# First and last states turned by VectorE blocks and a DRAM round trip instead of TensorE transposes

**Trace summary.** One profiled execution on the slowest core, in us unless ns is written; L12 is line 12 of the kernel. 1 busy time (PEld: TensorE's weight loads), 2 busy tenths in 40 slices (PEclk: granted clock), 3 DMA queues, 4 the chain that ended last, 5 costly groups with the idle time before them and its releaser, 6 DMA issues.

```text
span 997.7 us, 12070 instructions
## 1 busy us (share of the span) xinstructions
PE 979.1 (98%) x4325; PEld 789.9 (79%) x4325; DVE 671.3 (67%) x1164; ACT 491.7 (49%) x812; POOL 28.9 (3%) x42
## 2 busy tenths in 40 slices
PE   7999999999999999999999999999999999999997
PEld 5788887888878888788887888878888788878886
DVE  6667756676666766667757677566866668665764
ACT  4555455444545444544545454454544555444543
POOL 3000000000000000001000010000000000000000
PEclk9999999999999999999999999999999999999999
DMA  5121112210122201222011310113111221112111
GB/s 210 43 85 43 43 43 84 84 63 21 42 84 84 80 4 44 82 105 63 0 63 63 122 47 21 63 63 105 42 41 43 78 91 42 42 63 64 42 43 43
DMA packets 31779, 62.08 MB, mean 62 GB/s; under 512 B 3466, under 2 KB 20372, under 8 KB 31636
## 3 DMA queue, kind: packets, MB, share of 16 engines
q1 hardware_dynamic: 31744, 61.88, 18.0%
q10 hardware_dynamic: 20, 0.01, 0.0%
HBM read 28.32 MB, written 25.17 MB: 54 GB/s over the span
## 4 chain that ended last, share of the span: by engine, by line
PE 97%; DVE 1%; issue 1%; POOL 0%; ACT 0%; DMA 0%; DVEq 0%; POOLq 0%
PE bank L303 94%; PE bank L317 1%; PE bank L325 1%; DVE adjT_lo L567 0%; DVE hn_lo L571 0%; DVE h_last L630 0%; DVE cand L627 0%; DVE stats L576 0%; POOL w_rows L283 0%; DVE hf_lo L571 0%; POOL rstd L279 0%; PE bank L355 0%; DVE h_first L588 0%; DMA x_in<-in_x 0%; ACT cand L547 0%
## 5 line engine op out<-in xcount | busy, mean ns | idle before, releaser
L671 DVE TENSOR_TENSOR rh<-r_buf,hf 128x512 f32<-128x512 f32 x96 | 66.3, 692 | 162.9 <-ACT r_buf L526 162.9
L303 PE MATMUL bank<-adjT_hi,hn_hi 128*128 128x512 f32 x384 | 152.3, 397 | 0.1
L303 PE MATMUL bank<-adjT_hi,hn_lo 128*128 128x512 f32 x384 | 152.1, 396 | 0.0
L303 PE MATMUL bank<-adjT_lo,hn_hi 128*128 128x512 f32 x384 | 152.0, 396 | 0.0
L547 ACT ACTIVATE cand<-bank,gate_bias 128x512 f32<-128x512 f32 x96 | 66.1, 688 | 145.9 <-PE bank L303 145.9
L567 DVE TENSOR_TENSOR a_lo<-bank,a_hi 128x512 fp32r<-128x512 f32 x96 | 65.3, 687 | 66.1 <-ACT a_hi L471 65.6
L627 DVE TENSOR_TENSOR cand<-z_buf,cand 128x512 f32<-128x512 f32 x96 | 65.1, 678 | 66.0 <-ACT cand L547 65.2
L471 ACT ACTIVATE a_hi<-bank 128x512 fp32r<-128x512 f32 x96 | 56.4, 599 | 93.1 <-PE bank L303 93.1
L526 ACT ACTIVATE r_buf<-bank,gate_bias 128x512 f32<-128x512 f32 x96 | 66.1, 688 | 72.8 <-PE bank L303 72.8
L471 ACT ACTIVATE u_kept<-bank 128x512 f32<-128x512 f32 x96 | 57.3, 597 | 83.3 <-PE bank L303 83.3
L303 PEld LDWEIGHTS bank<-adjT_hi,hn_lo 128*128 128x128 f32 x384 | 72.3, 188 | 17.6
(11 more groups left out here) (80 smaller groups left out, 1881.8 us busy)
## 6 DMA issues: line engine op xcount, KB each, us to landing
bounce<-h_blocks SPq DMA_DIRECT2D x32, 512.0 KB, 2.6
h_nodes<-bounce SPq DMA_DIRECT2D x128, 128.0 KB, 2.9
x_in<-in_x SPq DMA_DIRECT2D x16, 512.0 KB, 4.5
x_out<-x_in SPq DMA_DIRECT2D x16, 512.0 KB, 2.9
out<-x_out SPq DMA_DIRECT2D x14, 512.0 KB, 2.7
w_rows<-in_L_gnn_w_w SPq DMA_DIRECT2D x3, 512.0 KB, 8.2
adj_rows<-in_adj SPq DMA_DIRECT2D x1, 1024.0 KB, 5.6
out<-x_out SPq DMA_DIRECT2D x4, 256.0 KB, 2.1
```

The source lines that it names most:

```text
L303: last = pe.matmul(dst[:, :], w, m, start=start and i == 0, stop=stop and i == len(passes) - 1, skip_group_check=onto)
L671: dve.tensor_tensor(rh[:, c, :], r_buf[:, c, :], hf[s][:, c, :], ALU.mult).then_inc(rh_ready, 1)
```

**Timings so far.**

| what | value |
|---|---|
| time, median of 3 runs | 999.57 us |
| profiled execution, its time and its span | 999.46 us, 997.7 us |
| TensorE matmul busy, share of the span | 979.1 us, 98% |
| VectorE busy, ScalarE busy | 671.3 us (67%), 491.7 us (49%) |
| granted TensorE clock, mean | 0.999 |
| TensorE transposes of first states, x128 | 17.3 us, 273 ns median of one |
| TensorE transposes of last states, x128 | 16.6 us, 272 ns median of one |
| VectorE block transposes of 128x512, x64 | 45.5 us, 712 ns mean of one |
| store of 512 KB to the bounce, median to landing | 2.6 us |
| loads of 128 KB from the bounce, median to landing | 2.9 us |

**Computes.**

```python
h = jnp.maximum(_layernorm(x, axis=-1), 0.0)
for _ in range(3):
    a_in = jnp.einsum('nm,bmd->bnd', adj, h)
    a_out = jnp.einsum('nm,bmd->bnd', adj, h)
    av = jnp.concatenate([a_in, a_out], axis=-1)
    z = sigmoid(av @ w3_w.T + w3_b + h @ u3_w.T + u3_b)
    r = sigmoid(av @ w4_w.T + w4_b + h @ u3_w.T + u3_b)
    hv = tanh(av @ w5_w.T + w5_b + (r * h) @ u5_w.T + u5_b)
    h = (1.0 - z) * h + z * hv
out = x + h
```

**Change tried.** Thirty of the 32 groups of eight TensorE transposes are replaced. A last state is turned as the states between steps are: two VectorE block transposes, one store and four loads, and VectorE adds x out of `h_nodes`. A first state is turned by two VectorE block transposes into `f_blocks`, one store, and four loads into `f_feats`, from which ScalarE and VectorE split it; they do so now in the unit ahead of the one that uses it, behind the sum for z. TensorE still turns the first state of the first graph and the last state of the last graph. The places in the code are functions of all five engines' streams.

```diff
+        f_blocks = sb("f_blocks", [P, 4, C, M, 32])
+        f_feats = sb("f_feats", [P, 4, C, M, 32])
...
+        def turned_first(p, s, t=1):
+            return p * (SETS * 2) + (2 * (s - 1) + t + 1)
+        def hop_first(p, s):
+            return p * SETS + s
...
-        def kept_units(p, j):
-            return p * (UNITS - SETS) + (j + 1)
+        def hop_count(p, j):
+            return p * UNITS + (j + 1)
+        def by_quarters(h, c):
+            return h[:, c, :].rearrange("p (m q i) -> p m q i", m=M, i=32)
+        def feats_of(c):
+            return f_feats[:, :, c, :, :].rearrange("p q m i -> p m q i")
...
             def hop(p, j):
-                sp.wait_ge(blocks_turned, kept(p, j))
-                sp.sem_inc(sp_passed, 1)
-                sp.dma_start(bounce, h_blocks[:, :, :, :, :].rearrange("p q m c i -> p (q m c i)")).then_inc(blocks_stored, 16)
-                sp.wait_ge(blocks_stored, 16 * kept_units(p, j))
-                sp.sem_inc(sp_passed, 1)
-                rows = bounce.rearrange("(f i) (q e) -> q i f e", f=4, q=4)
+                sp.wait_ge(blocks_turned, unit(p, j))
+                sp.sem_inc(sp_passed, 1)
+                sp.dma_start(h_bounce, h_blocks[:, :, :, :, :].rearrange("p q m c i -> p (q m c i)")).then_inc(blocks_stored, 16)
+                sp.wait_ge(blocks_stored, 16 * hop_count(p, j))
+                sp.sem_inc(sp_passed, 1)
+                rows = h_bounce.rearrange("(f i) (q e) -> q i f e", f=4, q=4)
                 for q in range(4):
                     sp.dma_start(h_nodes[32 * q:32 * q + 32, :, :, :, :].rearrange("p f m c i -> p f (m c i)"),
                                  rows[q]).then_inc(nodes_landed, 16)
+            def hop_to_features(p, s):
+                sp.wait_ge(firsts_turned, turned_first(p, s))
+                sp.sem_inc(sp_passed, 1)
+                sp.dma_start(f_bounce, f_blocks[:, :, :, :, :].rearrange("p f c m i -> p (f c m i)")).then_inc(firsts_stored, 16)
+                sp.wait_ge(firsts_stored, 16 * hop_first(p, s))
+                sp.sem_inc(sp_passed, 1)
+                sp.wait_ge(hf0_hi_ready, graph(p, s) - C)
+                sp.sem_inc(sp_passed, 1)
+                rows = f_bounce.rearrange("(q i) (f e) -> f i q e", f=4, q=4)
+                for f in range(4):
+                    sp.dma_start(f_feats[32 * f:32 * f + 32, :, :, :, :].rearrange("p q c m i -> p q (c m i)"),
+                                 rows[f]).then_inc(feats_landed, 16)
             def slot(p, j, first, last):
-                if 0 < j < UNITS - 1:
+                if first:
+                    hop_to_features(0, 1)
+                elif j:
                     hop(p, j - 1)
+                else:
+                    hop(p - 1, UNITS - 1)
+                    store_and_refill(p - 1, 1)
                 if j == 2 and not last:
                     for s in range(SETS):
                         next_x(p + 1, s)
-                if j == 0 and not first:
-                    store_and_refill(p - 1, 1)
+                if j >= UNITS - SETS and not last:
+                    hop_to_features(p + 1, j - (UNITS - SETS))
                 if j == UNITS - 1 and not last:
...
                     prepare(len(PREP) - 1)
                     pe.wait_ge(prep_hi, EARLY + 1)
                     pe.wait_ge(prep_lo, EARLY + 1)
-                elif j == 0:
-                    turn_last(p - 1, 1)
-                elif j == UNITS - 1:
-                    turn_last(p, 0)
                 for c in range(C):
                     linear("w3", agg_z[c], c, a_hi, a_lo).then_inc(z_done, 1)
                 if first:
...
                     pe.wait_ge(cand_ready, unit(*before(p, j)))
                 for c in range(C):
                     linear("w5", cand_ps[c], c, a_hi, a_lo, stop=False)
-                if j == 0:
-                    if first:
-                        pe.wait_ge(bias_copied, 1)
-                    else:
-                        pe.wait_ge(out_summed, graph(p - 1, 1))
-                    turn_first(p, 1)
-                elif j == UNITS - 1 and not last:
-                    pe.wait_ge(out_summed, graph(p, 0))
-                    turn_first(p + 1, 0)
             pe.wait_ge(ident_ready, 1)
             for m in range(M):
                 prepare(m)
-            turn_first(0, 0)
+            turn_first()
             pairs(pe, slot)
             candidate_end(PAIRS - 1, UNITS - 1)
-            pe.wait_ge(out_summed, graph(PAIRS - 1, 0))
-            turn_last(PAIRS - 1, 1)
+            turn_last()
...
+            def take_first_turned():
+                for c in range(C):
+                    act.wait_ge(first_turned, c + 1)
+                    relu(hf[0][:, c, :], turned[c][:, :])
+                    relu(hf_hi[0][:, c, :], turned[c][:, :]).then_inc(hf0_hi_ready, 1)
             def take_first(p, s):
-                for c in range(C):
-                    act.wait_ge(first_turned, graph(p, s, c))
-                    relu(hf[s][:, c, :], turned[c][:, :])
-                    relu(hf_hi[s][:, c, :], turned[c][:, :]).then_inc(hf0_hi_ready, 1)
+                act.wait_ge(feats_landed, HOP * hop_first(p, s))
+                for c in range(C):
+                    relu(by_quarters(hf[s], c), feats_of(c))
+                    relu(by_quarters(hf_hi[s], c), feats_of(c)).then_inc(hf0_hi_ready, 1)
...
-                    if j < SETS:
-                        take_first(p, j)
...
                 if first:
                     split_first(0, 1)
+                if j == 0:
+                    take_first(p, 1)
+                if j == UNITS - 1 and not last:
+                    take_first(p + 1, 0)
                 for c in range(C):
                     act.wait_ge(z_summed, unit(p, j, c))
...
+            def turn_first(p, s, fresh=False):
+                if not fresh:
+                    dve.wait_ge(feats_landed, HOP * (hop_first(p, s) - 1))
+                for t in range(2):
+                    dve.wait_ge(normed, graph(p, s, t))
+                    dve.transpose(f_blocks[:, :, :, parts_of_bank(t), :].rearrange("p f c m i -> p m c f i"),
+                                  h_first[s][:, parts_of_bank(t), :]).then_inc(firsts_turned, 1)
+            def take_first_turned():
+                for c in range(C):
+                    dve.wait_ge(hf0_hi_ready, c + 1)
+                    relu_low(hf_lo[0][:, c, :], turned[c][:, :], hf_hi[0][:, c, :]).then_inc(hf0_lo_ready, 1)
             def take_first(p, s):
                 for c in range(C):
                     dve.wait_ge(hf0_hi_ready, graph(p, s, c))
-                    relu_low(hf_lo[s][:, c, :], turned[c][:, :], hf_hi[s][:, c, :]).then_inc(hf0_lo_ready, 1)
+                    low(hf_lo[s][:, c, :], hf[s][:, c, :], hf_hi[s][:, c, :]).then_inc(hf0_lo_ready, 1)
             def prepare(i):
                 dve.wait_ge(prep_hi, i + 1)
...
             def add_x(p, s):
                 dve.wait_ge(x_copied[s], 16 * (p + 1))
+                dve.sem_inc(dve_passed, 1)
+                dve.wait_ge(nodes_landed, HOP * hop_count(p, UNITS - SETS + s))
+                for t in range(2):
+                    dve.tensor_tensor(by_blocks(x_out[s], t), nodes_by_chunk(t), by_blocks(x_out[s], t),
+                                      ALU.add).then_inc(out_summed, 1)
+            def add_x_turned():
+                dve.wait_ge(x_copied[1], 16 * PAIRS)
                 for t in range(2):
                     b = parts_of_bank(t)
-                    dve.wait_ge(last_turned, graph(p, s, t))
-                    dve.tensor_tensor(x_out[s][:, b, :], turned[t][:, :].rearrange("p (b d) -> p b d", d=D),
-                                      x_out[s][:, b, :], ALU.add).then_inc(out_summed, 1)
+                    dve.wait_ge(last_turned, t + 1)
+                    dve.tensor_tensor(x_out[1][:, b, :], turned[t][:, :].rearrange("p (b d) -> p b d", d=D),
+                                      x_out[1][:, b, :], ALU.add).then_inc(out_summed, 1)
             def new_h(p, j, c):
...
             def turn_blocks(p, j, c):
                 dve.wait_ge(h_ready, unit(p, j, c))
+                src = h_last[j % SETS] if j >= UNITS - SETS else hf[j % SETS]
                 dve.transpose(h_blocks[:, :, :, c, :].rearrange("p q m i -> p m q i"),
-                              hf[j % SETS][:, c, :].rearrange("p (m q i) -> p m q i", m=M, i=32)).then_inc(blocks_turned, 1)
+                              src[:, c, :].rearrange("p (m q i) -> p m q i", m=M, i=32)).then_inc(blocks_turned, 1)
             def slot(p, j, first, last):
                 s = j % SETS
...
                     q = before(p, j)
                     for c in range(C):
                         new_h(*q, c)
-                        if q[1] < UNITS - SETS:
-                            turn_blocks(*q, c)
+                        turn_blocks(*q, c)
                     if q[1] < UNITS - SETS:
                         for c in range(C):
```

(54 more changed lines are left out.)

**After the run.** Run time went down by 3.3%.

The changed kernel takes 966.29 us (median of 4 runs, 966.21 to 966.73) against 999.67 us before (now 4 runs, 999.53 to 999.87): a ratio of 0.9666, 95% interval 0.9652 to 0.968. That is a gain of 33.4 us; the prediction had 31.1.

The account below looks back on a forecast made before the run. TensorE, busy for 98% of the span, was taken to set the time: 999.57 - 26.1 (transposes) - 5.3 (waits) = 968.2, plus a little for the start, giving 968.5 us, range 966.5 to 973.5.

Parts of the forecast that it names:

- The main cause: TensorE's stream: 30 of 32 groups of eight transposes leave the path at 0.87 us each, 26.1 us.
- The second cause: Ahead of the first u3 product: TensorE's eight waits of 0.66 us each vanish, 5.3 us.
- The reading against the row's label: First u3 product: the trace says issue, but it waits for VectorE's hf_lo write, ending 42.19 against 42.29.
- The allowance for the start: Very first round trip, read soon after landing: at most about a microsecond returns; 0.3 us kept in the sum.
- The added work: VectorE's 60 block transposes at 0.71 us and round trips of about 7.3 us fit off TensorE's path.
- The way to a slower kernel: Data landing late at two places of each pair returns 34.5 us, about 1003 us; chance of slower 0.03.

**Why the prediction named the right causes and fell short of the gain.**

**The main cause held.** The prediction said that TensorE sets the time and that 30 groups of eight transposes leave its stream at 0.87 us each, 26.1 us. With these transposes put back into the changed kernel, unread, it took 992.44 us instead of 966.29: 26.15 us, 0.872 us a group. So most of the 33.4 us gained came from these transposes leaving the stream of the engine that sets the time.

**The second cause held, its size was the step that failed.** In the old kernel TensorE waited eight times, once in the second unit of each pair, ahead of its first product with the u3 weights. The prediction priced each of these waits at the idle time that the trace shows before that product, 0.66 us, 5.3 us in all. They cost 7.1 us: with only the split of the second graph's first state (ScalarE makes its high half, VectorE its low half) moved to the end of the unit before, the old kernel took 992.55 us against 999.64 us, 0.89 us a wait. The idle time in a row runs from the drawn end of the last product, and a product is drawn 0.39 us long although products start every 0.23 us. So 0.16 us in which the next product could already have begun do not show as idle, and the second product behind the gap starts another 0.08 us late. The Trainium skill, page "Perfetto Trace Analysis", section "Per-instruction lifecycle", says that the end of a TensorE instruction is estimated from its size and a memory delay and is not observed. This trace fits that, since rows of 0.39 us begin 0.23 us apart, but it does not prove it. With the split put back to the start of the second unit in the changed kernel, it took 974.39 us: the rows said 6.2 us of waits and 8.1 us were lost, again 0.24 us more for each wait.

**The reading against the row's label held.** The trace put the eight waits down to TensorE's own issue; the prediction put them down to VectorE's part of the split of the second graph's first state, which ended 0.10 us before the product. Moving only that split took the waits away, and putting it back brought them back. Both runs moved ScalarE's part (the high half) together with VectorE's part (the low half), and TensorE's code waits for both; that VectorE's was the one it lacked rests on the order of their ends in the old kernel, 41.46 and 42.19, with the product at 42.29.

**The allowance for the start was not needed.** The prediction kept 0.3 us for the first round trip, whose data is read soon after it lands. ScalarE waited 0.75 us for it, but the first u3 product of the next unit still began 0.23 us behind the product before it.

**The added work cost nothing, as predicted.** With 30 groups of unread transposes put back, the changed kernel had all of the round trips and block transposes and took 992.44 us; the old kernel with the early split had none of them and took 992.55 us. The way to a slower kernel that the prediction named, data that lands so late that it holds TensorE up, did not occur: after the first unit the trace shows no instruction that waited for a landed state.

The measured 966.29 us lies 2.2 us below the predicted 968.5 us and just below the range that began at 966.5: 1.9 us come from the price of the waits (7.2 us by the starts of products against 5.3 us), 0.3 us from the allowance. The two parts measured one at a time, 26.15 us and 7.1 us, make 33.2 of the 33.4 us gained.

**What to carry to other kernels.**

When one engine's stream is the whole path, price each thing in it by the starts of the instructions around it, from the last undisturbed one to the second one behind the disturbance, less the two usual steps; here neither the durations nor the idle times of matmul rows added up to the path. When an operand is made by another engine, look at which instruction ends just before the wait does, and move that one earlier: here a change of order on two engines, without the DRAM round trips, gave 7.1 us by itself. Work taken off the engine that sets the time can go to a less busy one if that engine's own order leaves a gap at the place where it goes: VectorE went from 67% to 73% busy and held TensorE up nowhere.

**What the runs showed that was not expected.**

A wait of TensorE cost 0.23 to 0.24 us more than the idle time in its row, in two kernels (0.66 against 0.89 us; 0.78 against 1.01 us).

The releaser that the trace names was not the last one either time: it names issue in the old kernel, and ScalarE's high half in the changed kernel with the split put back, but in each the product began 0.10 us behind the end of VectorE's low half, which it also waits for.

A 128x128 float32 transpose is drawn at 272 ns in the rows but took 0.109 us on the path (0.872 us for eight, the restart of the next product included). The Trainium skill, page "TensorE: Matmul & The Clock Gate", section "Part 4: PE-mode transpose", gives about 275 ns for one 128x128 bf16 transpose inside a kernel. The float32 rows here, at 272 ns, come close to that figure as the drawn duration of one; the run with the transposes put back shows that each of a group of eight costs less than half of it.

The DMA traffic rose from 62 to 94 MB without any effect on the step of the products: 0.23 us in both traces, at a granted clock of 0.999 before and 0.998 after.
